# First attention: score units for the row maxima placed by the columns of TensorE and DVE

**Profile.** How to read it: one execution, slowest core, us unless ns; L and a number is a source line. 1 busy time by engine, 2 the same in 40 slices (tenths; PEclk the granted TensorE clock), 3 DMA queues, 4 the chain that set the end, 5 groups by cost and what they waited for, 6 DMA issues and landing times. The chain is left out here.

```text
span 3340.6 us, 47934 instructions
## 1 busy us (share of the span) xinstructions
PE 2486.6 (74%) x13282; PEld 1398.0 (42%) x13304; DVE 2299.3 (69%) x3855; ACT 1197.0 (36%) x2079; POOL 1720.7 (52%) x2154
## 2 busy tenths in 40 slices
PE   7885798989999998768876666666438777489644
PEld 4553343333333333246653433333215554465332
DVE  6775687777777777335652999999978999223535
ACT  2332265556556555635542222222111111241113
POOL 6776133333333333323320699999952777337772
PEclk9897699999999999979997888888658888798777
DMA  4455865656556565122211000000013422785214
GB/s 147 158 182 152 184 98 86 94 87 97 89 92 92 88 94 87 38 86 83 84 60 60 0 26 26 30 32 14 13 36 98 129 79 62 260 311 153 62 53 151
DMA packets 283455, 315.08 MB, mean 94 GB/s; under 512 B 56210, under 2 KB 233991, under 8 KB 280196
## 3 DMA queue, kind: packets, MB, share of 16 engines
q1 hardware_dynamic: 260868, 270.39, 34.5%
q0 software_dynamic: 21248, 33.95, 3.3%
q10 hardware_dynamic: 1152, 8.39, 0.6%
HBM read 213.68 MB, written 122.69 MB: 101 GB/s over the span
## 5 line engine op out<-in xcount | busy, mean ns | idle before, releaser
L736 DVE TENSOR_REDUCE att_neg<-att_ps_ring 128x1 f32<-128x512 f32 (+3 forms) x1216 | 748.1, 656 | 289.6 <-PE att_ps_ring L635 253.2
L702 ACT ACTIVATE att_probs<-att_ps_t 128x1024 f32<-128x1024 f32 (+3 forms) x768 | 583.3, 808 | 454.5 <-PE att_ps_t L652 449.7
L632 PE MATMUL att_ps_ring<-att_K,att_Q 96*128 96x512 bf16 (+3 forms) x1536 | 464.5, 345 | 43.0 <-DMA att_V<-v_aug 41.2
L652 PE MATMUL att_ps_t<-att_Q,att_K 99*128 99x512 bf16 (+3 forms) x1536 | 367.0, 335 | 82.2 <-DMA att_Q<-att_neg_rows 77.2
L666 PE MATMUL att_ps_o<-att_probs,att_V 128*32 128x512 f32 (+3 forms) x3072 | 340.9, 516 | 1.7 <-POOL att_probs L609 0.9
L608 POOL TENSOR_TENSOR att_beat<-att_idle 128x1 f32<-128x1 f32 x512 | 99.7, 195 | 427.1 <-ACT att_probs L702 426.2
L632 PEld LDWEIGHTS att_ps_ring<-att_K,att_Q 96*128 96x128 bf16 x1536 | 148.7, 100 | 364.3 <-DVE att_neg L736 218.7
L1339 PE MATMUL ax_ps_in<-ax_wi,ax_xT 128*128 128x512 f32 (+2 forms) x768 | 272.2, 485 | 17.3 <-ACT ax_xT L1399 11.1
L1263 POOL TENSOR_TENSOR ax_pv<-ax_v,ax_pr 128x2048 f32<-128x2048 f32 x60 | 271.9, 4531 | 1.2 <-POOL ax_pr L1285 0.3
L1470 DVE TENSOR_TENSOR ax_prod<-ax_qkd 128x2048 f32<-128x2048 f32 x64 | 226.5, 3550 | 30.9 <-ACT ax_qkd L1414 29.4
L597 POOL TENSOR_TENSOR att_y_sb<-att_o_sb,att_inv_wide 128x512 f32<-128x512 f32 x64 | 79.7, 1266 | 302.8 <-DMA att_inv_wide<-inv_d 302.8
(11 more groups left out here) (240 smaller groups left out, 4638.3 us busy)
## 6 DMA issues: line engine op xcount, KB each, us to landing
q_parts<-qkv_parts SPq DMA_DIRECT2D x64, 384.0 KB, 3.5
att_Q<-q_parts SPq DMA_DIRECT2D x192, 128.0 KB, 6.2
att_K<-q_parts SPq DMA_DIRECT2D x192, 128.0 KB, 6.8
v_aug<-qkv_va SPq DMA_DIRECT2D x16, 1024.0 KB, 6.6
att_V<-v_aug SPq DMA_DIRECT2D x32, 512.0 KB, 10.1
att_inv_wide<-inv_d SPq DMA_DIRECT2D x32, 512.0 KB
ex_wgu<-fn_expert_gate_up_w_dram SPq DMA_DIRECT2D x64, 256.0 KB, 3.9
qkv_xin<-in_L_attn_x_dram SPq DMA_DIRECT2D x16, 512.0 KB, 6.6
```

Of the source, the lines that this page charges most:

```text
L632: mm = pe.matmul(bank[:, at * w:(at + 1) * w], Q[s.slot][0:KROWS, j, i * P:(i + 1) * P], K[s.slot][0:KROWS, j, HALF * c:HALF * c + w], sta ...
L652: mm = pe.matmul(ps_t[:, hp, x, 0:w], K[s.slot][0:KROWS + SPLITS, j, kt * P:(kt + 1) * P], Q[s.slot][0:KROWS + SPLITS, j, q0:q0 + w], star ...
L702: act.activation(probs[:, a % BUFS, 2 * hp:2 * hp + 2, 0:w], ps_t[:, hp, :, 0:w], ACT.Exp, scale=SCALE).then_inc(exp_done, 1)
L736: dve.tensor_reduce(neg[:, c, :].rearrange("p (j i) -> p j i", i=KT)[:, heads.start:heads.stop, i], bank[:, 0:len(heads) * w].rearrange("p ...
```

**Starting point.**

| what | us |
|---|---|
| time, median of 3 runs (3339.25 to 3344.96) | 3342.66 |
| profiled execution, its own time | 3342.0 |
| its span | 3340.6 |
| PE busy, whole span | 2486.6 (74%) |
| DVE busy, whole span | 2299.3 (69%) |
| DVE maxima (L736), 1216 | 748.1, mean 0.656 each |
| ACT exponentials (L702), 768 | 583.3, mean 0.808 each |
| PE score units for the maxima (L632), 1536 matmuls | 464.5 |
| PE masks on them (L635), 1024 matmuls | 210.3 |
| PE scores for the exponentials (L652), 1536 matmuls | 367.0 |
| PE products with the values (L666), 3072 matmuls | 340.9 |
| window 500 to 700 us: PE, DVE, ACT busy | 184.00, 147.77, 118.28 |
| window 700 to 900 us: PE, DVE, ACT busy | 180.00, 145.63, 116.08 |

**Task.**

```python
q, k, v = (heads(q), heads(k), heads(v))
q = _rope(q)
k = _rope(k)
att = jnp.einsum('bhqd,bhkd->bhqk', q, k) * (1.0 / np.sqrt(D))
causal = jnp.tril(jnp.ones((T, T), dtype=bool))
att = jnp.where(causal, att, -jnp.inf)
att = jax.nn.softmax(att, axis=-1)
y = jnp.einsum('bhqk,bhkd->bhqd', att, v)
```

**Patch.** The order of the units and of the turn stays. The weight of a gap becomes the same in all three places of a pair, where the gap behind the values had counted about double. A unit goes behind the first gap at which the columns that TensorE has gone through (gaps and the units placed so far) have reached, as a share of their total, what DVE has to go through before the unit. Before, each unit counted 2 and the turn 1, whatever their widths, and only the gaps' columns were counted.

```diff
--- before.py
+++ after.py
@@ -388,18 +388,37 @@
     NU = len(UNIT)
     width = [HALF * (c + 1) - q0 for c, _, q0 in PAIR]
     GAPS = [(a, gap) for a in range(NP) for gap in range(3)]
-    weight = [2 * width[a] + P if gap < 2 else 4 * width[a] + 3 * P for a, gap in GAPS]
+    weight = [2 * width[a] + P for a, gap in GAPS]
 
     NEG_STEPS = 5
 
     FLOW = [("max", x, 1) for x in range(NU // 2, NU)] + [("max", x, 2) for x in range(NU // 2)]
     FLOW[NU // 2 + NEG_STEPS + 1:NU // 2 + NEG_STEPS + 1] = [("turn", 0, 1)]
-    COST = {"max": 2, "turn": 1}
+
+    def made(kind, x):
+
+        if kind == "turn":
+            return SPLITS * P
+        heads, i, c, w = UNIT[x]
+        return len(heads) * (w + (P if HALF * c + w == (i + 1) * P else 0))
+
+    def taken(i):
+
+        kind, x, d = FLOW[i]
+        split = P if NU // 2 <= i < NU // 2 + NEG_STEPS else 0
+        return split + (HALF // 2 if kind == "turn" else len(UNIT[x][0]) * UNIT[x][3] + P)
+
+    made_all = sum(weight) + sum(made(kind, x) for kind, x, _ in FLOW)
+    taken_all = sum(taken(i) for i in range(len(FLOW)))
     PLACED = []
+    made_before, taken_before, gap = weight[0], 0, 0
     for i, (kind, x, d) in enumerate(FLOW):
-        share = sum(COST[k] for k, _, _ in FLOW[:i + (kind == "turn")]) / sum(COST[k] for k, _, _ in FLOW)
-        gap = next(g for g in range(len(GAPS)) if share * sum(weight) < sum(weight[:g + 1]))
+        while gap + 1 < len(GAPS) and made_before * taken_all < taken_before * made_all:
+            gap += 1
+            made_before += weight[gap]
         PLACED.append((GAPS[gap], kind, x, d))
+        made_before += made(kind, x)
+        taken_before += taken(i)
 
     def ring_uses(first, more):
 
```

**Predicted.** The prediction took SP's loop to bound the kernel, with ring stalls hidden. Nothing gained there and about 4 us lost as likeliest, with sides of 3320 and 3373 us, led to 3346 us, between 3326 and 3364.

**Outcome.** The edit hardly moved the run time (+0.39%).

| what | before | after |
|---|---|---|
| time, median of 11 runs each | 3344.66 us (3336.93 to 3352.07) | 3358.62 us (3342.40 to 3370.66) |
| ratio after / before | | 1.0039, 95% interval 1.0021 to 1.0057 |
| span of the profiled execution | 3340.6 us | 3366.2 us |
| ACT's last copy of the first attention starts at | 1406.30 us | 1428.51 us |

The kernel became slower by about 14 us. The profiled execution of after stands 9 us above its median (it took 3367.6 us), so its trace shows the loss enlarged: 25.6 us of span, 22.2 of them by the last copy of the first attention.

What follows compares the result with a forecast made beforehand.

Steps and rivals of the forecast that it cites:

- the stage is bound by SP's loop and not by the ring of banks: PE waits for SP's rows of maxima; ring stalls, 179.7 us, are mostly hidden, so saving them gains nothing of 32 us.
- the turn keeps its gap and the rows are held by SP: The turn stays in pair 8's last gap; its copy ends some us before SP gets to the rows.
- the two units ahead of the first product are the one term on the loop: At a step's start, four units instead of two cost 0.3 us in 12 to 15 steps, about 4 us.
- The likeliest case: Whole kernel: time within 0.2% of before, chance 0.48, against 0.22 for faster and 0.30 for slower.
- The prediction's line for the slower side: On the loop, a whole 1 us lost in each of 30 steps gives 3373 us; slower had chance 0.30.

**Why the prediction was right on the mechanism and wrong on its size.**

**The main cause, in one sentence.** The new rule puts four score units instead of two ahead of each step's first product with the values; ACT's copy of that product's result comes 0.5 to 0.95 us later, SP's DMA queue waits for the copy in more steps, and everything behind it in SP's order, up to the rows of maxima that start the next step on TensorE, comes later. The kernel went from 3344.66 to 3358.62 us, ratio 1.0039. With the placement put back in the first of a step's twelve pairs alone (pair 0, which holds these units) it stood at 0.9999 of the kernel before on the same chip; with the kernel before and the placement of that pair alone changed at 1.0033; with no unit ahead of the product at 0.9981.

**That the stage is bound by SP's loop and not by the ring of banks: right.** The prediction said that the 179.7 us in which TensorE's weight loads wait for a free one of the three PSUM banks are hidden, and that fewer of them would only lengthen PE's wait for the rows of maxima. They did not become fewer (183.5 us after the change, in 297 waits instead of 262). With the changed placement everywhere but in pair 0, the time was the one of before, 3330.48 against 3330.60 us on the same chip. The evener spread over the other eleven pairs brings nothing and costs nothing that these runs could tell from noise.

**That the turn keeps its gap and the rows are held by SP: right.** The turn is TensorE's transpose of the maxima, which DVE copies out and SP moves into `Q` as rows for the next step; the prediction took it to be done before SP comes to it. Its gap is the same by both rules. In the kernel before SP issued the broadcast load of the inverse 0.9 to 4.7 us after DVE had started its copy of the rows, and the rows only behind that, since the inverse's broadcast stands ahead of them in SP's order. PE's wait for the rows still grew with the new placement, from 71.6 to 81.4 us between 400 and 1300 us, as SP's loop became longer.

**That the two units ahead of the first product are the one term on the loop: right, and its size is the step that failed.** The prediction put it at 0.3 us in each of 12 to 15 steps, about 4 us; the median rose by 14 us. The trace has 0.64 us for each of 27 turns of the loop (33.34 against 32.70 us), 17.2 us, in an execution 9 us above the median. Two things were missed.

First, the delay was priced at about 0.6 us, or up to 1 us with masks, and then cut to 0.3. At the full clock the two units cost 0.5 us. But TensorE runs a part of the steps' starts at a granted clock of 0.53 to 0.55, near the lower of its two levels (1.2 of 2.4 GHz), and there they cost 0.95 us (from 5.60 to 6.55 us up to the end of the copy). The mean over the 27 starts rose by 0.94 us, from 4.49 to 5.43. Of these starts 8 were at the full clock throughout, where it had been 11; why fewer was not isolated.

Second, the number of steps in which SP waits for the copy was put at 12 to 15, little above the 11 of before. In the other steps the copy had only 0.2 to 3 us to spare, and a later copy eats that: the waits went from 11 to 17 in 400 to 1300 us, and their mean from 0.56 to 1.05 us, 11.6 us more in all.

Added up along SP's order over the 27 turns, the way from the broadcast load to the transfer of the sums, which holds these waits, became 14.2 us longer. The way from there to the store of the inverse became 6.1 us shorter, and the wait from that store to the next broadcast load 9.1 us longer. That last one was 9.6 to 10.0 us in a turn in the traces of all seven kernels, 9.7 before and 10.0 after; whether the placement has a part in its growth was not isolated.

The Trainium skill, TensorE: Matmul & The Clock Gate, section "Part 1: The HAM clock gate", gives start to start of back-to-back 512-column matmuls as 426.7 ns cold and 215.7 ns warm. The trace agrees within 3%: from a step's first two 512-column scores to the matmul behind them it is 0.83 us (1050.02 to 1050.85) in a stretch at a granted 0.54 and 0.44 us (1153.26 to 1153.70) in one at 1.00, so 0.415 and 0.22 us each.

**The chances.** The likeliest case was "within 0.2%" with 0.48, and the outcome was a slower kernel, which had 0.30. The predicted 3346 us lies 12.6 us under the measured time, which is inside the range of 3326 to 3364. The way was forecast, and by the right cause, but with about 4 us for 14. The prediction's line for the slower side, a whole microsecond in each of 30 steps for 3373 us, overshot: on the loop it was 0.64.

**The path itself was tested, not only the units.** When the last pair's product and its copy were taken ahead of the wait for the rows, the two placements took the same time, 3330.85 us with the new one and 3332.31 us with the old on one chip, and SP waited for the copy once instead of 18 times. So the two units hurt through that copy; a loss by another way was not seen.

**What to carry to other kernels.**

When work that has slack is dealt out between the products of a busy engine, ask for each product who waits for its result, and keep fillers away from the one whose result starts a DMA chain; an even spread by columns knows nothing of that. Where two chains take turns in setting a loop, a delay on one of them must be priced against the spare time of each turn: the waits it makes grow both in number and in length. And the place right behind a long wait is the dearest for fillers on TensorE, since they may run there at the lower clock: here two units cost 0.95 us there and 0.5 us at the full clock.

**What the runs showed of the hardware.**

- The length of the wait alone did not decide about the clock. After an idle time of 2.73 us (at 1050.02) TensorE ran at a granted 0.54, after 3.13 us (at 1153.26) at 1.00. What else decides was not isolated.
- A product with the values over 512 columns and four heads took 1.06 us at the full clock and 1.93 us at the low one.
- A tiny store can be the longest wait of a loop. The broadcast load that waits for the inverse's store follows it by 8.2 to 11.4 us while thirteen loads stand ahead of the store in SP's queue (in the kernel before, issued at 722.70, with the broadcast at 732.08), and by 1.4 to 2.4 us once the stage has no loads left, as in the timeline of after:

```profile
1359.30 0.34 SPq L554 DMA_DIRECT2D inv_d<-att_inv  x1
1361.67 0.56 SPq L557 DMA_DIRECT2D att_inv_wide<-inv_d  x1
```

  The broadcast load waits for that store alone, 2.37 us here. The Trainium skill, DMA: Bandwidth & Descriptors, section "Queues, rings and completion order", says that each DMA engine consumes the descriptors of a ring in their order; the two delays agree with a store that stands behind the loads, but no run here put it on another queue.
